# Attention and routed experts on one core: the small TensorE jobs of a quad at other places, and the split parts stored in their own quad

## The edit

The list of jobs of a quad is put into another order: xT from step 4 to step 0 (step 1 in a batch's first quad), mT from 1 to 2, qkv from 6 to 4, valsT from 3 to 6 (5 in the second quad), counts from 2 to 3, proj from 0 to 1. counts and proj are issued behind the value product of their step instead of ahead of it. SyncE stores the parts of a quad at the end of the stage that projects it, where it did so at the start of the next, and loads the stacks ahead of the maxima; x and the expert weights are loaded at other places of its queue. GpSimd computes the layer norm's deviation later in its stage. The hardware loop covers one batch less. In the expert half GpSimd's final deviation stands four blocks earlier.

```diff
--- before.py
+++ after.py
@@ -56,7 +56,7 @@
 
 
 
-    SOONER = [("xT", 2, -3, 7), ("qkv", 2, -3, 7), ("xT", 3, -2, 4), ("qkv", 3, -2, 6)]
+    SOONER = [("xT", 2, -3, 7), ("qkv", 2, -3, 7), ("xT", 3, -2, 2), ("qkv", 3, -2, 4)]
 
     def __init__(self, batches):
         self.quads = 4 * batches
@@ -77,22 +77,22 @@
         s = 4 * b + i if not inner else 8
         early = not inner and s in (-2, -1)
         kinds = []
-        if at == 0 and i == 2 and (inner or 1 <= b <= self.batches):
-            kinds.append("proj")
         if at == 5 and i == 3 and (inner or 1 <= b <= self.batches):
             kinds.append("x1T")
-        if at == 1 and (inner or 0 <= s + 1 < self.quads):
+        if at == (1 if i == 0 else 0) and not early and (inner or s + 4 < self.quads):
+            kinds.append("xT")
+        if at == 1 and i == 2 and (inner or 1 <= b <= self.batches):
+            kinds.append("proj")
+        if at == (1 if not inner and s == -1 else 2) and (inner or 0 <= s + 1 < self.quads):
             kinds.append("mT")
-        if at == 2 and i == 1 and (inner or 2 <= b <= self.batches):
+        if at == 3 and i == 1 and (inner or 2 <= b <= self.batches):
             kinds.append("counts")
-        if at == 3 and (inner or 0 <= s - 2 < self.quads):
+        if at == 4 and not early and (inner or s + 4 < self.quads or 0 <= s + 1 < self.quads):
+            kinds.append("qkv")
+        if at == (5 if i == 1 else 6) and (inner or 0 <= s - 2 < self.quads):
             kinds.append("valsT")
-        if at == 4 and not early and (inner or s + 4 < self.quads):
-            kinds.append("xT")
         if at == 7 and i == 3 and (inner or 1 <= b <= self.batches):
             kinds.append("gate")
-        if at == 6 and not early and (inner or s + 4 < self.quads or 0 <= s + 1 < self.quads):
-            kinds.append("qkv")
         if at == 7 and i == 1 and (inner or 1 <= b <= self.batches):
             kinds.append("oT")
         own = [(kind, b, i) for kind in kinds]
@@ -320,10 +320,10 @@
 
             for s in range(-4, 8):
                 stage(s // 4, s % 4)
-            with eng.Fori(2, B - 1) as b:
+            with eng.Fori(2, B - 2) as b:
                 for i in range(4):
                     stage(b, i)
-            for s in range(QUADS - 4, QUADS + 1):
+            for s in range(QUADS - 8, QUADS + 1):
                 stage(s // 4, s % 4)
 
         def choose(dve, b, at):
@@ -739,60 +739,67 @@
                     sp.dma_start(w13[:, E, 1, :], ws3).then_inc(experts_loaded, 16)
                     sp.dma_start(w2[:, E], ws2.rearrange("(c f) d -> f c d", f=P)).then_inc(experts_loaded, 16)
 
+            def load_stack(b, i):
+
+                q, par, st = 4 * b + i, (i + 3) % 2, (i + 3) % 4
+                need(sp, parts_stored, 16 * (q + 4))
+
+                if has(b, i, -1):
+                    need(sp, b_ready, 16 * q)
+                if isinstance(b, int) and q + 3 < 4:
+
+                    sp.wait_ge(ones_set, q + 4)
+                for r in range(3):
+                    sp.dma_start(qs[PR * r:PR * (r + 1), st],
+                                 parts_dram[par, 0].rearrange("h i (d c) t -> (i d) h (c t)", d=HD)) \
+                      .then_inc(stack_loaded[par], 16)
+                for row, i0, i1 in K_ROWS:
+                    sp.dma_start(ks[row:row + HD * (i1 - i0), st],
+                                 parts_dram[par, 1, :, i0:i1].rearrange("h i (d c) t -> (i d) h (c t)", d=HD)) \
+                      .then_inc(stack_loaded[par], 16)
+
+            def load_maxima(b, i):
+
+                sp.wait_ge(job_read, jobs.number("mT", b, i) + 1)
+                for m in range(2):
+                    sp.dma_start(qs[KR + m:KR + m + 1, (i + 1) % 4].rearrange("p h x -> p (h x)"), m2[:, m, :]) \
+                      .then_inc(m_loaded, 16)
+
+            def store_parts(b, i):
+
+                q, par = 4 * b + i, i % 2
+                need(sp, split_done, q + 5)
+
+                need(sp, stack_loaded[par], 16 * STACK_DMAS * (2 * b + i // 2 + 2))
+                sp.dma_start(parts_dram[par].rearrange("k h i p t -> p (k h i) t"),
+                             parts[:].rearrange("p k h i t -> p (k h i) t")).then_inc(parts_stored, 16)
+
             def stage(b, i):
                 q = 4 * b + i
-                if isinstance(b, int) and q == -3:
+                ramp = isinstance(b, int) and q < 0
+                if isinstance(b, int) and q == -4:
                     load_x(-1, 2)
                     load_x(-1, 3)
-                if has(b, i, 4) and not (isinstance(b, int) and q < 0):
-                    load_x(b, i)
                 if has(b, i, 3):
-
-                    n, par = q + 3, (i + 3) % 2
-                    need(sp, split_done, n + 1)
-
-                    need(sp, stack_loaded[par], 16 * STACK_DMAS * (2 * b + (i + 3) // 2))
-                    sp.dma_start(parts_dram[par].rearrange("k h i p t -> p (k h i) t"),
-                                 parts[:].rearrange("p k h i t -> p (k h i) t")).then_inc(parts_stored, 16)
-                def load_maxima():
-
-                    sp.wait_ge(job_read, jobs.number("mT", b, i) + 1)
-                    for m in range(2):
-                        sp.dma_start(qs[KR + m:KR + m + 1, (i + 1) % 4].rearrange("p h x -> p (h x)"), m2[:, m, :]) \
-                          .then_inc(m_loaded, 16)
-
-                ramp = isinstance(b, int) and q < 0
-                if has(b, i, 1) and not ramp:
-                    load_maxima()
-                if has(b, i, 3):
-                    need(sp, parts_stored, 16 * (n + 1))
-
-                    if has(b, i, -1):
-                        need(sp, b_ready, 16 * q)
-                    st = (i + 3) % 4
-                    if isinstance(b, int) and n < 4:
-
-                        sp.wait_ge(ones_set, n + 1)
-                    for r in range(3):
-                        sp.dma_start(qs[PR * r:PR * (r + 1), st],
-                                     parts_dram[par, 0].rearrange("h i (d c) t -> (i d) h (c t)", d=HD)) \
-                          .then_inc(stack_loaded[par], 16)
-                    for row, i0, i1 in K_ROWS:
-                        sp.dma_start(ks[row:row + HD * (i1 - i0), st],
-                                     parts_dram[par, 1, :, i0:i1].rearrange("h i (d c) t -> (i d) h (c t)", d=HD)) \
-                          .then_inc(stack_loaded[par], 16)
-                if has(b, i, 1) and ramp:
-                    load_maxima()
+                    load_stack(b, i)
+                if has(b, i, 1):
+                    load_maxima(b, i)
+                if ramp:
+                    store_parts(b, i)
+                if has(b, i, 5) and not (isinstance(b, int) and q < -1):
+                    load_x(b + (i + 1) // 4, (i + 1) % 4)
+                if isinstance(b, int) and 0 <= q < 8:
+                    load_expert_weights(q)
                 if finishing(b) and i == 0:
 
                     if not isinstance(b, int) or b > 1:
                         need(sp, job_read, jobs.number("proj", b - 1, 2) + 1)
                     for low in range(4):
                         sp.dma_start(xres[32 * low:32 * low + 32], x_perm[b - 1, low]).then_inc(xr_loaded, 16)
+                if has(b, i, 4) and not ramp:
+                    store_parts(b, i)
                 if routing(b) and i == 0:
                     store_x1(sp, b - 1)
-                if isinstance(b, int) and 0 <= q < 8:
-                    load_expert_weights(q)
 
             run_stages(sp, stage)
 
@@ -831,8 +838,6 @@
 
             def stage(b, i):
                 q = 4 * b + i
-                if finishing(b) and i == 2:
-                    deviation(pool, b)
                 if scattering(b) and i == 3:
 
                     if has(b, i, 3):
@@ -862,6 +867,8 @@
                     pool.tensor_tensor(v[:, (i + 1) % 2, :, :, 0:HD], v_raw[:],
                                        bv[:, None].broadcast_to([P, 4, NCH, HD]), ALU.add).then_inc(v_ready, 1)
 
+                if finishing(b) and i == 2:
+                    deviation(pool, b)
                 if routing(b) and i == 0:
                     copy_rows(pool, b - 2)
                 if scattering(b) and i >= 2:
@@ -931,6 +938,8 @@
             act.activation(pv_sb[:], pvp[:], ACT.Copy).then_inc(pv_copied, 1)
 
         def attention_vector(dve):
+            PLACES = (4, 6, 7)
+
             def split_weights(e):
 
                 dve.wait_ge(experts_loaded, 16 * 7)
@@ -959,10 +968,10 @@
                             dve.wait_ge(const_done, CONSTS)
                         choose(dve, b - 2, at - 1)
                         choose(dve, b - 2, at)
-                    if i == 1 and at == 2 and routing(b):
+                    if i == 1 and at == 3 and routing(b):
                         read_counts_job(dve, b)
-                    if i == 1 and at >= 3 and at % 2 and routing(b):
-                        place(dve, b - 2, at // 2 - 1)
```

(12 more changed lines are left out.)

## The computation

```python
qkv = (x @ w_qkv + b_qkv).reshape(B, 16, S, 24)
q, k, v = jnp.split(qkv, 3, axis=-1)
attn = jax.nn.softmax(jnp.einsum('bhqd,bhkd->bhqk', q, k) / sqrt(8), axis=-1)
vals = jnp.einsum('bhqk,bhkd->bhqd', attn, v).transpose(0, 2, 1, 3).reshape(B, S, 128)
x = layernorm(x + vals @ w_out + b_out)
gates = sigmoid(xf @ Wg)                      # xf: 4096 x 128
vals, idx = top_k(gates, 2); vals = vals / vals.sum(-1)
w = zeros(T, 8).at[rows, idx].add(vals)
shared = silu(xf @ Ws1) * (xf @ Ws3) @ Ws2
h = silu(einsum('td,edf->tef', xf, We1)) * einsum('td,edf->tef', xf, We3)
routed = einsum('tef,efd,te->td', h, We2, w)
x = layernorm(x + (shared + routed) / 3)
```

## The kernel as it stood

| what | value |
| --- | --- |
| median of three runs | 686.26 us (681.9 to 688.14) |
| profiled execution: its own time, span | 683.72 us, 682.0 us |
| granted TensorE clock, mean | 0.985 of full speed |
| busy TensorE matmul / VectorE / ScalarE / GpSimd | 638.3 / 547.2 / 423.5 / 270.3 us |
| busy maxima (scoreA), 256 | 304.3 us |
| busy exponentials (scoreB), 512 | 278.3 us |
| matmuls of scoreB, scoreA, pvp | 195.0, 193.3, 138.5 us |
| chain that ended last: TensorE, GpSimd, VectorE, transfers, ScalarE | 60%, 10%, 9%, 4%, 4% |

### Its profile

How to read it: one execution, slowest core, us unless ns; L and a number is a source line. 1 busy time by engine, 2 the same in 40 slices (tenths; PEclk the granted TensorE clock), 3 DMA queues, 4 the chain that set the end, 5 groups by cost and what they waited for, 6 DMA issues and landing times.

```text
span 682.0 us, 16170 instructions
## 1 busy us (share of the span) xinstructions
PE 638.3 (94%) x4643; PEld 319.2 (47%) x4643; DVE 547.2 (80%) x1271; ACT 423.5 (62%) x970; POOL 270.3 (40%) x403
## 2 busy tenths in 40 slices
PE   7899899999999999999999999999899989999980
PEld 5443333333333434344343333333248878888770
DVE  4897677779998997998899799797658757888774
ACT  2066677767677767667767767766734336666662
POOL 3312112323144435314434432530515416677774
PEclk9999999999999999999999999999989999999995
DMA  4657756343433334433343342340132033454432
GB/s 84 120 120 168 133 131 143 83 92 105 85 77 75 81 56 84 98 77 66 85 72 64 90 100 50 66 90 14 52 108 60 28 75 92 121 156 141 132 119 77
DMA packets 161969, 62.61 MB, mean 92 GB/s; under 512 B 110570, under 2 KB 155628, under 8 KB 161920
## 3 DMA queue, kind: packets, MB, share of 16 engines
q1 hardware_dynamic: 155008, 46.66, 32.1%
q0 software_dynamic: 5616, 13.26, 6.5%
q10 hardware_dynamic: 1296, 2.10, 0.8%
HBM read 37.97 MB, written 24.19 MB: 91 GB/s over the span
## 4 chain that ended last, share of the span: by engine, by line
PE 60%; issue 11%; POOL 10%; DVE 9%; DMA 4%; ACT 4%; SPq 1%; POOLq 0%; ACTq 0%; DVEq 0%
PE pvp L1052 17%; PE scoreB L1027 15%; PE scoreA L1013 13%; POOL y_dram L1245 7%; DVE mx L947 5%; DMA parts_dram<-parts 2%; ACT prob L920 2%; PE shared L535 2%; PE shared L524 1%; PE pvp L996 1%; DMA ks<-parts_dram 1%; PE shared L519 1%; POOL prob L1230 1%; PE shared L543 1%; PE shared L554 1%
## 5 line engine op out<-in xcount | busy, mean ns | idle before, releaser
L947 DVE TENSOR_REDUCE mx<-scoreA 128x2 f32<-128x1024 f32 x256 | 304.3, 1219 | 63.3 <-PE scoreA L1013 60.8
L920 ACT ACTIVATE prob<-scoreB 128x512 f32<-128x512 f32 x512 | 278.3, 600 | 123.4 <-PE scoreB L1027 123.0
L1027 PE MATMUL scoreB<-qs,ks 74*128 74x512 bf16 x512 | 195.0, 383 | 6.4 <-ACT prob L920 3.0
L1013 PE MATMUL scoreA<-ks,qs 72*128 72x512 bf16 x512 | 193.3, 383 | 6.2 <-DMA ks<-parts_dram 3.6
L1052 PE MATMUL pvp<-prob,v 128*32 128x512 f32 x1024 | 138.5, 614 | 0.8 <-ACT pv_sb L912 0.8
L1013 PEld LDWEIGHTS scoreA<-ks,qs 72*128 72x128 bf16 x512 | 49.4, 99 | 138.3 <-DVE mx L947 70.4
L1027 PEld LDWEIGHTS scoreB<-qs,ks 74*128 74x128 bf16 x512 | 49.2, 97 | 100.8 <-ACT prob L920 78.9
L1245 POOL DMA_INDIRECT y_dram<-prob x71 | 70.1, 987 | 43.8 <-issue 30.2
L498 POOL DMA_INDIRECT slots_dram<-rows,slot_i x64 | 63.5, 993 | 56.4 <-DMA ks<-parts_dram 31.3
L847 POOL CAST parts<-qk 128x256 bf16<-128x256 f32 x32 | 12.7, 398 | 177.9 <-ACT v_raw L573 166.6
L1640 PE MATMUL scoreB<-w,prob 128*128 x284 | 43.6, 276 | 0.0
(11 more groups left out here) (178 smaller groups left out, 919.9 us busy)
## 6 DMA issues: line engine op xcount, KB each, us to landing
qs<-parts_dram SPq DMA_DIRECT2D x96, 96.0 KB
parts_dram<-parts SPq DMA_DIRECT2D x32, 192.0 KB
slots_dram<-blank POOLq DMA_DIRECT2D x9, 520.0 KB
prob<-slots_dram SPq DMA_DIRECT2D x71, 65.0 KB, 1.9
ks<-parts_dram SPq DMA_DIRECT2D x64, 64.0 KB
prob<-y_dram SPq DMA_DIRECT2D x7, 512.0 KB, 3.6
ks<-parts_dram SPq DMA_DIRECT2D x32, 96.0 KB
xin<-in_L_attn_x SPq DMA_DIRECT2D x32, 64.0 KB, 2.3
```

Source lines behind the costliest of these rows:

```text
L920: act.activation(prob[:, i % 2, j, 2 * u + c, :], scoreB[:, c], ACT.Exp, scale=SCALE).then_inc(exp_done, 1)
L947: dve.tensor_reduce(mx[:, i % 2, at // 2, at % 2 * 2:at % 2 * 2 + 2], scoreA[:, at % 2], AX.X, ALU.max).then_inc(max_done, 1)
L1013: ins = pe.matmul(scoreA[:, at % 2, c], qs[0:KR, st, j, qc * P:(qc + 1) * P], ks[0:KR, st, j, :], start=True, stop=True)
L1027: pe.matmul(scoreB[:, c], ks[0:KM, i, j, kc * P:(kc + 1) * P], qs[0:KM, i, j, :], start=True, stop=True).then_inc(b_ready, 1)
```

## A guess before measuring

The prediction took TensorE to bound the steady attention, busy 57.53 of 58 us. From 686.3 us it took 8 for the jobs' places and 2 for the sooner store, giving 676.5 us, between 669 and 686.

## Timing with the edit

Run time went down by 0.61%.

The changed kernel takes 0.9939 of the time before (95% interval 0.9909 to 0.9968), 0.6% less. Its executions spread from 677.0 to 699.8 us (before: 680.3 to 688.1); the ratio leaves out those more than 1.5% above the fastest of their kernel, which are nine of the changed kernel's 19 and none of the 19 before, and over all 19 the medians are 686.05 us and, before, 684.37 us. The profiled execution took 684.17 us with a span of 682.4 us, as long as the one before (682.0 us), so the two traces show where time was won and where it was given back.

What follows compares the result with a forecast made beforehand.

Steps and rivals of the forecast that it cites:

- The predicted 8 us from the places of the jobs: Steady attention: small jobs in even steps, one per pair, gain about 1 us per batch, 8 us in all.
- The strongest rival: Steady attention: waits for VectorE's reading cost 0.4 us in each of 32 quads, 699 us at worst; slower by over 1%: 0.13.
- The predicted 2 us in the first quads: While expert weights load: the parts' store, issued half a quad sooner, mostly leaves the chain of waits, gaining 2 us.
- The range: Whole kernel: time between 669 and 686 us.
- The expert half was expected to stay: Expert half, after the attention: its time should not move.

## Review

### Why the forecast direction was right and its steps were not

**The main cause.** The kernel gains 0.6% and not more because the new places of TensorE's small jobs make the steady attention slower, where most of the gain was expected: a batch takes 58.9 us instead of 58.2, mostly as VectorE's work piles up at the end of the batch's third quad. What is gained lies at the start and at the end of the attention, and at the start the expert weights, queued just ahead of the store of the split parts, can take it back. The lead over the kernel before, in us, by ScalarE's copies of the finished value products (one at the start of each quad's stage), in the profiled execution of three kernels:

| kernel | 2nd copy | 6th | 27th | 32nd (last) | end of the span |
| --- | --- | --- | --- | --- | --- |
| changed | 2.5 | -2.1 | -4.8 | -2.4 | -0.4 |
| changed, two pieces of VectorE's placement moved | 2.1 | 0.6 | 0.3 | 3.3 | 4.5 |
| changed, expert weights loaded late | 2.4 | 5.7 | 2.8 | 5.6 | 3.8 |

The profiled execution of the changed kernel took 684.2 us, the shortest one 677.0 us. That the shorter ones keep more of the lead at the start, and so make the 0.6%, is inferred from the last row; no trace of one of them shows it. At the end of the attention part of the lead is the clock: from 494 to 501 us the profile before has a mean granted clock of 0.51, after 12 us in which TensorE was busy for 9.5, and in these three profiles it is whole there. Why is open.

**The predicted 8 us from the places of the jobs: wrong, with the wrong sign.** In five profiled executions with the new places 2.7 to 2.9 us were lost to the kernel before from the sixth to the 27th copy. The prediction priced a job by its slot in TensorE's order: partly free in an even step, paid just ahead of a value product. That price is right where nothing else holds TensorE up: in a batch's first quad the pair of steps with valsT (the values turned) fell from 3.56 to 3.29 us, and the quad from 13.72 to 13.45 us. The step that failed was to add up these gains for TensorE alone and to treat the reading engines as a remote risk. valsT is read by VectorE, and in steps 5 to 7 of the third quad VectorE also has the routing's placement; read at step 6, everything comes in one row, VectorE enters the fourth quad late, and TensorE finds the bank for its scores still unread. The fourth quad went from 15.24 to 15.94 us, and its first pair from 3.27 to 3.73 us. With two pieces of that placement moved to steps 0 and 4, and TensorE's order untouched, that first pair fell from 3.73 to 3.15 us and the quad to 15.36 us. With the old places of the jobs, and all else changed, a batch took 58.3 us again instead of 58.9; with the new places alone in the kernel before, 58.7 to 59.0 us instead of 58.2.

**The strongest rival was the right one, too large.** It had TensorE wait for VectorE's reading of jobs that now stand closer together, by 0.4 us in each of 32 quads. The loss is 0.3 us in the second and 0.7 us in the fourth quad of a batch, and none in the others. In the second quad the chain of waits also runs through VectorE (the reading of the values, the choice of experts, the maxima), and then valsT waits 0.9 us for ScalarE to read the projection just ahead of it (292.5 to 293.4 us), as the prediction had it; no run took the two apart, so there the cause is argued. Of the fourth quad's loss 0.1 us stays with VectorE's two pieces moved; the chain there has the job gate wait for the reading of valsT, but that too was not taken apart.

**The predicted 2 us in the first quads: mis-sized, as the store did not leave the chain.** The prediction let the store of the parts leave the chain of waits because it would be issued sooner. It was issued 3.6 us sooner (59.24 against 62.80 us), and the second copy came 2.5 us sooner. But a transfer of weights of 1 MB now stood only 0.5 us ahead of it in the same queue (1.7 us before), and it took 10.94 us on the chain, against 9.38 us before; the one after it still had 8.6 us from its issue to the loads behind it. In the changed kernel's profile TensorE then waited 1.8 us for the stack, the granted clock went to its lower level from 75.5 us for 13.7 us, and a stage that takes 13.3 us without the weights took 21.2 us. With the weights taken out of the first five quads the sixth copy came at 129.2 us, against 137.0 us in the changed kernel and 134.9 us before. How much of these 5.7 us the kernel before would also gain from late weights, no run shows. The Trainium skill, in "DMA: Bandwidth & Descriptors", section "Queues, rings and completion order", says that each DMA engine takes the descriptors of a ring in ring order. The trace agrees: from the store's issue to the stack's it took 11.0 us behind the weights and 3.8 us without them, and the store's small packets began to move in numbers only at 63.3 us, 4.1 us after its issue, against about 1 us without the weights.

**The range held partly by luck.** The time fell between the bounds because a loss in the steady part, forecast as a gain, met gains elsewhere whose places and sizes the sum did not have. The outcome, within 1% of the time before, had been given a chance of 0.27.

**Which part of the change shortens the start.** Moving the store across the border of a stage is not it: with the store put back at the start of the next stage the second copy stayed at 73.9 us. Nor are the places of the jobs alone: with them in the kernel before, the second copy came at 77.1 us (76.5 before). With the old places and all else changed it came at 75.3 us. It takes both, in the whole time too: the places alone measured 1.0002 of the time before, all else alone 1.0067, both together 0.9939. The likely reason is that the parts are ready sooner and the stacks are loaded without the maxima ahead of them; which of SyncE's moves does its part was not separated.

**The expert half was expected to stay.** In eight traces the scattering of its results took 105.3 to 108.2 us with no order by kernel, so nothing is shown against that.

### What to carry to other kernels

A job's price on the busiest engine is only half of it: write down, step by step, what the engine that reads its result does in the same step, and check for pile-ups at the end of a stage, since here VectorE, 88% busy (51.25 of 58 us), handed its lateness to the next stage. A bulk load that is not needed for hundreds of microseconds, as the expert weights here, should not be queued just ahead of a small transfer that the next stage waits for. And measure by stage with a ruler such as one copy per stage: here two spans of equal length hid a gain of 2.5 us, a loss of 5.8 us in a single stage and a loss of 0.7 us in each steady batch.

### What was not expected of the hardware

A short wait was followed by a loss far larger than itself, and not every time. In the changed kernel's profile TensorE waited 1.8 us for a stack and then ran for 13.7 us at the lower clock (mean 0.54 from 75 to 90 us). With two pieces of VectorE's work moved it waited 2.1 us in the same stage, and the clock was at its lower level for 3.4 us (0.50 from 77.7 to 81 us). In the profile before it waited 1.7 us for a stack at 78.16 us and the clock stayed whole.
